# Fourier-layer network with a token stage: the head's product on 32x64 tiles, four PSUM bank pairs that change roles, last layer in half-y units

## The chip, the cores and the metric

The kernel runs on 8 cores of one Trainium2 chip, each with 8 of the 64 images; no core talks to another. The metric is the device time in microseconds of the slowest core. The trace is of core 7, the slowest of its execution.

## The reference: what is computed

```
h = conv1x1(concat(x, grid), p_w, p_b)            # 64 images of 64x64, 32 channels
for i in range(4):
    x1 = fourier_layer(h, fw[i])                  # rfft2, 12+12 x 12 modes mixed over channels, irfft2
    x1 = relu(conv1x1(x1, w1_w[i], w1_b[i]))
    x1 = conv1x1(x1, w2_w[i], w2_b[i])
    h = h + x1
h = conv1x1(relu(conv1x1(h, q1_w, q1_b)), q2_w, q2_b)   # 4 hidden values, then 1
# then two token stages on the 64x64 result of each image:
# attention with layernorm, and a top-2 mixture of 8 experts, each added to h
```

## The kernel before, in words

The state is held as a spectrum of 24 x 12 modes for 32 channels. The real image is made only where the ReLU needs it, and what follows the ReLU is linear, so each layer's share of the head can be added up by itself: w2 of the layer and q1 are multiplied once (`t.a_rep`), and the head's product (`q_product`, L678) multiplies the ReLU's output r by it. For that the weights hold, for each channel, its 4 head values times an identity over y (`eye`); GpSimd spreads them and splits them into f16 high and low parts (`q_split`, L356 to L361). Most products are in f16, as high x high, high x low and low x high.

A layer l runs on TensorE (PE) in this order, from the loop at the end of the tensor block:
- `d_product` (L691): the spectrum along x of the last layer's r; `lift` (L546): w2 onto it, in six parts of 32x32 tiles; VectorE adds it to the state (L1015, L1017), and ScalarE (L901) and VectorE (L1020) place the sum as weights.
- `mix` (L577): 9 groups of 8 f32 matmuls on 128x64 tiles, each copied out by ScalarE (L904) or VectorE (L1027); `to_channels` (L587): 18 transposes, combined by ScalarE (L909) and VectorE (L1035).
- `w1_mix` (L599, L602): the channel product w1 in four quarters, each split into high and low by ScalarE (L912) and VectorE (L1045).
- `t_product` (L616), the inverse transform along x, split by L886 (high, ScalarE) and L999 (low, VectorE); `u_product` (L640), along y: 12 matmuls on 32x128 tiles, for 4 channels of all y; there are 8 such units n, and for each L929 (ScalarE, the ReLU and the high half) and L1062 (VectorE, the low half) write r. `g_product` (L656) turns r back along y, behind each unit.
- The head's product of layer l - 1 is cut into 16 pieces of 6 matmuls, (n, i), and `fill(count)` puts them at five places of layer l: 2 ahead of `d_product`, 1 behind `lift`, 2 ahead of `w1_mix`, 5 behind it, 6 behind the first `t_product`. The last layer has no next one: its product for n - 1 stands behind unit n.

PSUM has eight banks with fixed names: T, U and G are pairs, Q0 and Q1 single. The sums of the head's product stand in Q0 and Q1, which the odd units of u use too, so ScalarE copies the sums out behind the first split of t (L921), ahead of unit 1, and GpSimd adds them to `head_acc` (L374). Behind the loop VectorE adds the last layer's sums, ScalarE takes the ReLU, L757 multiplies by q2, and the token stages follow.

## Time and profile before

| | us |
|---|---|
| time, median of the 2 runs | 272.97 (271.59 to 274.34) |
| the profiled execution | 272.97 |
| its span on core 7 | 271.2 |
| TensorE busy, matmuls | 253.2 |
| VectorE busy | 149.0 |
| ScalarE busy | 117.1 |
| GpSimd busy | 112.0 |

The profiled execution is timed as a whole; its span goes from the first to the last instruction of the slowest core, and 1.8 us lie around it. Matmuls are pipelined: a matmul's own time is its way through the array, and the distance from one start to the next is what it costs. Layer 1's own work goes from 58.5 to 109.6 us, layer 2's to 160.7; the two are alike within 0.1 us, and layer 3 stands 102.22 us behind layer 1 at the start of its mixing.

### The profile page before, as it was taken

The numbers are of one execution on the slowest core, as the hardware profiler recorded it, in microseconds if no ns is written. First come the engines' busy times: TensorE is split into PE (matmuls) and PEld (weight loads), VectorE is DVE, ScalarE is ACT, GpSimd is POOL, SyncE is SP. The second block draws the span as 40 slices with busy tenths as digits, with TensorE's granted clock in tenths as the row PEclk, the third lists the DMA queues.
The fourth block names the chain that finished last, engine by engine and source line by source line (L and its number), as shares of the span: only waits on it lengthen the run. The fifth ranks groups of instructions, "written<-read, shape, count | busy, mean of one in ns | idle before, by whom it ended". The sixth has DMA issues, their size and how long they took to land.

```text
span 271.2 us, 8171 instructions; the slowest of 8 cores (267.2 to 271.2 us)
## 1 busy us (share of the span) xinstructions
PE 253.2 (93%) x3583; PEld 172.1 (63%) x3583; DVE 149.0 (55%) x358; ACT 117.1 (43%) x225; POOL 112.0 (41%) x95
## 2 busy tenths in 40 slices
PE   8877999999999999999999999999999988999892
PEld 4577855557987565788865557987444355475461
DVE  6241638755343477363318754443465477678784
ACT  2152338744342687253238754442444350551230
POOL 6000089630694466019314630599930024172312
PEclk9995999999999999999999999999999998999998
DMA  6999800000550000001600000000000000000000
GB/s 167 301 227 361 293 16 2 4 2 5 164 186 2 2 2 2 2 2 45 265 0 4 4 2 5 0 4 2 0 2 2 0 0 2 0 2 1 0 0 19
DMA packets 3368, 14.27 MB, mean 53 GB/s; under 512 B 905, under 2 KB 1094, under 8 KB 3206
## 3 DMA queue, kind: packets, MB, share of 16 engines
q1 hardware_dynamic: 3248, 13.67, 16.2%
q8 instruction: 28, 0.46, 0.7%
q10 hardware_dynamic: 86, 0.09, 0.2%
q14 instruction: 6, 0.05, 0.1%
HBM read 13.63 MB, written 0.13 MB: 51 GB/s over the span
## 4 chain that ended last, share of the span: by engine, by line
PE 82%; DVE 7%; ACT 4%; DMA 3%; issue 2%; POOL 1%; ACTq 0%; DVEq 0%
PE bank_q L678 15%; PE bank_u L640 8%; PE bank_q L640 6%; PE bank_g L577 6%; PE bank_g L656 5%; PE bank_t L616 5%; PE bank_u L577 4%; PE bank_q L481 4%; DMA pack_rows<-in_rows 3%; PE bank_t L577 3%; PE bank_t L691 2%; PE bank_t L599 2%; PE bank_g L640 2%; ACT s_block_diagonal L901 2%; PE bank_g L846 2%
## 5 line engine op out<-in xcount | busy, mean ns | idle before, releaser
L356 POOL TENSOR_TENSOR q_full<-pack_rest,q_w_spread 128x2048 f32<-128x2048 f32 x4 | 14.9, 3716 | 56.3 <-ACT q_w_spread L915 30.2
L1062 DVE SCALAR_TENSOR_TENSOR r_l<-bank_u,r_h 128x512 f16<-128x512 f32 x32 | 20.6, 685 | 22.7 <-ACT r_h L929 22.7
L678 PE MATMUL bank_q<-r_h,q_h 64*128 64x512 f16 x128 | 30.2, 378 | 0.0
L678 PE MATMUL bank_q<-r_l,q_h 64*128 64x512 f16 x128 | 30.1, 376 | 0.0
L678 PE MATMUL bank_q<-r_h,q_l 64*128 64x512 f16 x128 | 30.1, 376 | 0.0
L999 DVE TENSOR_TENSOR t_l<-bank_t,t_h 128x1024 f16<-128x1024 f32 x16 | 19.6, 1225 | 15.6 <-ACT t_h L886 14.2
L929 ACT ACTIVATE r_h<-bank_u 128x512 f16<-128x512 f32 x32 | 17.4, 595 | 18.3 <-PE bank_u L640 18.3
L481 PE MATMUL bank_q<-zeros 128*128 128x512 f16 x79 | 23.9, 434 | 0.9 <-DVE zeros L988 0.9
L886 ACT ACTIVATE t_h<-bank_t 128x1024 f16<-128x1024 f32 x16 | 16.5, 1029 | 11.8 <-PE bank_t L616 11.8
L656 PEld LDWEIGHTS bank_g<-pack_half,r_h 128*128 128x128 f16 x384 | 15.8, 96 | 7.4 <-issue 3.8
L431 POOL TENSOR_TENSOR s_block_diagonal<-s_block_diagonal,minus_half 128x2 f32<-128x2 f32 x8 | 5.6, 694 | 33.9 <-DVE s_block_diagonal L1110 33.8
L656 PE MATMUL bank_g<-pack_half,r_l 128*128 128x48 f16 x192 | 17.5, 183 | 1.7 <-DVE r_l L1062 1.3
L656 PE MATMUL bank_g<-pack_half,r_h 128*128 128x48 f16 x384 | 18.7, 184 | 0.2
L368 POOL TENSOR_TENSOR gs_l<-mode_products,gs_h 128x384 f16<-128x384 f32 x18 | 18.0, 999 | 1.4
L1062 DVE SCALAR_TENSOR_TENSOR r_l<-bank_q,r_h 128x512 f16<-128x512 f32 x24 | 15.4, 684 | 4.0 <-ACT r_h L929 4.0
L577 PE MATMUL bank_g<-mode_weights,s_block_diagonal 128*64 128x64 f32 x256 | 16.3, 284 | 1.4 <-ACT s_block_diagonal L901 1.4
L577 PEld LDWEIGHTS bank_g<-mode_weights,s_block_diagonal 128*64 128x64 f32 x256 | 15.4, 208 | 3.2 <-ACT s_block_diagonal L901 3.2
L901 ACT ACTIVATE s_block_diagonal<-s_spectrum 32x384 f32<-32x384 f32 x24 | 12.9, 536 | 10.2 <-DVE s_spectrum L1017 5.9
L640 PE MATMUL bank_u<-t_h,pack_half 32*128 32x512 f16 x128 | 16.6, 377 | 0.0
L656 PEld LDWEIGHTS bank_g<-pack_half,r_l 128*128 128x128 f16 x192 | 15.0, 96 | 2.3 <-DVE r_l L1062 2.3
L361 POOL TENSOR_TENSOR q_l<-q_full,q_h 128x2048 f16<-128x2048 f32 x4 | 16.3, 4074 | 0.3
L577 PE MATMUL bank_u<-mode_weights,s_block_diagonal 128*64 128x64 f32 x192 | 13.5, 284 | 2.9 <-issue 2.9
(273 smaller groups left out, 588.1 us busy)
## 6 DMA issues: line engine op xcount, KB each, us to landing
mode_weights<-in_w_modes SPq DMA_DIRECT2D x12, 768.0 KB, 11.1
mode_weights<-in_split SPq DMA_DIRECT2D x1, 2024.0 KB, 8.5
pack_rest<-in_rest SPq DMA_DIRECT2D x1, 559.5 KB, 14.8
head_acc<-in_x_head SPq DMA_DIRECT2D x4, 128.0 KB, 12.8
pack_half<-in_half SPq DMA_DIRECT2D x1, 312.0 KB, 15.6
pack_token<-in_token SPq DMA_DIRECT2D x1, 298.0 KB, 19.8
pack_fwd<-in_fwd SPq DMA_DIRECT2D x1, 160.0 KB, 3.0
pack_first<-in_first SPq DMA_DIRECT2D x1, 134.0 KB, 2.8
```

Of the source, the lines that this page charges most:

```text
L361: P.tensor_tensor(t.q[1][:, l % 2], t.q_full[:], t.q[0][:, l % 2], ALU.subtract).then_inc(q_rdy, 1)
L368: P.tensor_tensor(y_spectrum(t, 1, n), t.g_full[n % 2], y_spectrum(t, 0, n), ALU.subtract).then_inc(gp_low, 1)
L481: mm(bank, t.zeros[:].broadcast_to((128, 128)), t.zeros[:].broadcast_to((128, COLS)), start=True, stop=True)
L577: last = mm(o[:, :, j], t.s_bd[:, g, j, :, 2 * x3 + p], t.modes[l % 2][:, g, j, 2 * x3 + p], start=True, stop=True)
L640: last = mm(u_banks(l, n)[i], c["inv_y_" + b][own, 128 * k:128 * k + 128], t.t1[a][own, n // 2 % 2, k], start=(step == 0), stop=(step == 5))
L656: last = mm(o, t.r[a][:, n, i, 128 * q:128 * q + 128], c["fwd_y_" + b], start=(a == 0 and b == "h"), stop=(a == 1))
L678: last = mm(QB[h], t.q[b][half, l % 2, 2 * n + i].rearrange("p m y -> p (m y)"), t.r[a][half, n, i], start=(first and i == 0 and step == 0 ...
L886: A(t.t1[0][:, n % 2].rearrange("p k (b x) -> p k b x", x=S), T[:].rearrange("p (b k x) -> p k b x", k=2, x=S), cp).then_inc(t_high, 1)
L901: A(placed(t, g, k), spread(t, g, k), cp).then_inc(bd_act, 1)
L929: A(t.r[0][:, n, h], u_banks(l, n)[h], ACT.Relu).then_inc(r_high, 1)
L999: V.tensor_tensor(t.t1[1][:, n % 2].rearrange("p k (b x) -> p k b x", x=S), T[:].rearrange("p (b k x) -> p k b x", k=2, x=S), t.t1[0][:, n ...
L1062: V.scalar_tensor_tensor(t.r[1][:, n, h], u_banks(l, n)[h], 0.0, t.r[0][:, n, h], ALU.max, ALU.subtract).then_inc(r_low, 1)
```

## The change

The sums' layout changes. Before, a head matmul had 64 rows (2 channels x 32 y) and 128 columns (4 head values x 32 y). Now a unit's r has rows of 2 channels x 4 quarters of y, each quarter of y of two channels on 32 partitions (`YQ, Y16 = 4, 16`), so a head matmul has 32 rows and 64 columns (4 head values x 16 y). A quarter writes into a bank of its own, the two channel pairs i into the lower and the upper 64 partitions of it, and `head_fold` on GpSimd, behind the splitting of the token weights, brings both together. The inverse and forward tables along y are ordered to match, and `q_full` and `t.q` are half as wide.

- The eight banks are four pairs, a to d, and `ROLES` says for each layer which pair holds t, the even u units, g and the odd u units. The head's product of layer l goes into the four banks that are the odd and the g pair of layer l + 1. The lift, the mixing (now in rotation over four banks), the transposes and w1 of a layer use the other two pairs. Lift is ordered by group, its third group waits for the first one's sum, and w1's third and fourth quarter wait for the split of the first and second.
- `fill` puts whole n, 24 matmuls each: 2, 1, 1, then 1 in the middle of `w1_mix`, 1 behind it, 2 behind the first `t_product`.
- VectorE copies the four sum banks into `head_sums` (L1155 of the new kernel) in layer 1 and adds them in layers 2 and 3 (L1158); two stand behind the first low half of t, one behind each of the first two units. ScalarE no longer copies sums, and GpSimd no longer adds them by layer.
- In the last layer a unit is 8 channels by half of y: u on 64x128 tiles with a table of its own (`pack_last`, 256 KB, loaded behind the token constants), and the head's product for two units at once on 64x64 tiles (`q_product_last`), behind every second unit.
- The small product for the token stage (wv1, wo1) moves from behind `t_product` into the transposes.

```diff
--- before.py
+++ after.py
...
-    t.q = [sb(f"q_{i}", [128, 2, OP, MID, Y32], f16) for i in "hl"]
-    t.q_full = sb("q_full", [128, OP, MID, Y32])
+    t.q = [sb(f"q_{i}", [128, 2, OP, MID, Y16], f16) for i in "hl"]
+    t.q_full = sb("q_full", [128, OP, MID, Y16])
+    t.q_last = [sb(f"q_last_{i}", [128, OG, MID, Y16], f16) for i in "hl"]
     t.acc = sb("head_acc", [128, 2, COLS])
+    t.sums = sb("head_sums", [128, YQ, COLS])
...
-        T, U, G = (ctx.enter_context(nc.psum_tensor("bank_" + n, [128, 2 * COLS], f32)) for n in "tug")
-        Q0, Q1 = (ctx.enter_context(nc.psum_tensor("bank_" + n, [128, COLS], f32)) for n in ("q0", "q1"))
...
-        LEFT, RIGHT, LIFTED = (T0, T1, U0), (G0, G1, U1), (G, U, T)
-        MIX = (RIGHT, LEFT, RIGHT)
...
+        pairs = [ctx.enter_context(nc.psum_tensor(f"banks_{n}", [128, 2 * COLS], f32)) for n in "abcd"]
+        halves = [(x[:, 0:COLS], x[:, COLS:2 * COLS]) for x in pairs]
+        ROLES = [(0, 1, 2, 3), (3, 2, 0, 1), (1, 0, 3, 2), (2, 3, 1, 0)]
+        def t_pair(l):
+            return pairs[ROLES[l][0]]
+        def t_banks(l):
+            return halves[ROLES[l][0]]
+        def even_banks(l):
+            return halves[ROLES[l][1]]
+        def g_banks(l):
+            return halves[ROLES[l][2]]
+        def odd_banks(l):
+            return halves[ROLES[l][3]]
+        def q_banks(l):
+            return odd_banks(l + 1) + g_banks(l + 1)
+        def d_bank(l, g):
+            return (t_banks(l) + even_banks(l))[g]
+        def lift_pair(l, g):
+            return pairs[ROLES[l][g % 2]]
+        def mix_bank(l, n):
+            return (even_banks(l) + t_banks(l))[n % 4]
+        def turned(l, g, k):
+            n = GROUPS - 4 + (2 * k + g if g < 2 else k)
+            return mix_bank(l, n)
...
+                for h in range(2):
+                    for m in range(MID):
+                        at = 64 * h + Y16 * m
+                        sp.dma_start(t.acc[at:at + Y16].rearrange("p h n -> p (h n)"), d["x_head"][Y16 * h:Y16 * h + Y16]).then_inc(ld_img, 16)
...
+                sp.dma_start(t.pack["last"][:], d["last"]).then_inc(ld_last, 16)
...
-                def head_share(l):
-                    for h in range(2):
-                        pool.wait_ge(q_out, 2 * (l - 1) + h + 1)
-                        pool.wait_ge(acc_rdy, 2 * l)
-                        P.tensor_tensor(t.acc[:, h], t.acc[:, h], t.q_sum[:, h], ALU.add).then_inc(acc_rdy, 1)
+                def head_fold():
+                    pool.wait_ge(q_out, YQ * (L - 1))
+                    pool.wait_ge(s_add, L * KYG)
+                    P.tensor_copy(t.crossed[0:64], t.sums[64:128, 0:2]).then_inc(fold_step, 1)
+                    P.tensor_copy(t.crossed[64:128], t.sums[0:64, 2:4]).then_inc(fold_step, 1)
+                    pool.wait_ge(acc_rdy, 2)
+                    P.tensor_tensor(t.acc[0:64], t.acc[0:64], t.sums[0:64, 0:2], ALU.add).then_inc(fold_step, 1)
+                    P.tensor_tensor(t.acc[64:128], t.acc[64:128], t.sums[64:128, 2:4], ALU.add).then_inc(fold_step, 1)
+                    pool.wait_ge(fold_step, 4)
+                    P.tensor_tensor(t.acc[:], t.acc[:], t.crossed, ALU.add).then_inc(acc_rdy, 1)
...
                         pe.wait_ge(d_sb[g], l)
-                        if g == 1:
-                            pe.wait_ge(d_sb[2], l)
+                        if g < 2:
+                            pe.wait_ge(d_sb[g + 1], l)
+                    if g == 2:
+                        pe.wait_ge(s_add, l * KYG + 1)
...
-                    for g, a in ((0, 0), (1, 0), (0, 1), (2, 0), (1, 1), (2, 1)):
+                    for g, a in ((0, 0), (0, 1), (1, 0), (1, 1), (2, 0), (2, 1)):
...
-                    if g == 1:
-                        pe.wait_ge(s_add, (l + 1) * KYG)
                     for x3 in range(KX3):
-                        if g == 0 and x3 == 2:
+                        n = g * KX3 + x3
+                        if n == 0:
 
                             pe.wait_ge(s_add, l * KYG + 2)
-                        if g == 2:
-                            products_copied(pe, l, x3)
+                        if n == 2:
+                            pe.wait_ge(s_add, (l + 1) * KYG)
+                        if n >= 4:
+                            products_copied(pe, l, n - 4)
...
-                    if q == 3:
-                        pe.wait_ge(y_low, l * PAIRS + 1)
+                    if q >= 2:
+                        pe.wait_ge(y_low, l * PAIRS + q - 1)
+                    if l == L - 1 and q == 1:
+                        pe.wait_ge(wvo_sb, 2)
...
-                    elif n == 1 and l < L - 1:
-                        pe.wait_ge(q_out, 2 * l)
                     elif n == 1:
-                        pe.wait_ge(wvo_sb, 2)
+                        pe.wait_ge(q_out, YQ * (l - 1) + 2)
...
-                            own = slice(32 * (2 * (n % 2) + i), 32 * (2 * (n % 2) + i) + 32)
-                            last = mm(u_banks(l, n)[i], c["inv_y_" + b][own, 128 * k:128 * k + 128], t.t1[a][own, n // 2 % 2, k], start=(step == 0), stop=(step == 5))
+                            if l < L - 1:
+                                own = slice(32 * (2 * (n % 2) + i), 32 * (2 * (n % 2) + i) + 32)
+                                w = c["inv_y_" + b][own, 128 * k:128 * k + 128]
+                            else:
+                                own = slice(64 * i, 64 * i + 64)
+                                w = c["inv_q_" + b][own, 128 * (2 * k + n % 2):128 * (2 * k + n % 2) + 128]
+                            last = mm(u_banks(l, n)[i], w, t.t1[a][own, n // 2 % 2, k], start=(step == 0), stop=(step == 5))
...
+                    elif l > 0:
+                        pe.wait_ge(q_out, YQ * (l - 1) + 3 + n)
...
-                def q_product(l, n, pairs=(0, 1)):
-                    first, final = n == 0 and l < L - 1, n == OG - 1 and l != L - 2
-                    last_unit = l * OG + n == UNITS - 1
+                def q_product(l, n):
                     if n == 0:
                         pe.wait_ge(q_rdy, 2 * l + 2)
-                    pe.wait_ge(r_low, 2 * (l * OG + (n if l == L - 1 else OG - 1) + (0 if last_unit else 1)))
-                    if last_unit:
-                        pe.wait_ge(r_high, 2 * UNITS)
-                    for i in pairs:
+                        pe.wait_ge(r_low, 2 * (l * OG + OG - 1))
+                    if n == OG - 1:
+                        pe.wait_ge(r_low, 2 * (l + 1) * OG)
+                    for step, (a, b) in enumerate(((0, 0), (0, 1), (1, 0))):
+                        for y in range(YQ):
+                            own = slice(32 * y, 32 * y + 32)
+                            for i in range(2):
+                                last = mm(q_banks(l)[y][64 * i:64 * i + 64], t.q[b][own, l % 2, 2 * n + i].rearrange("p m y -> p (m y)"), t.r[a][own, n, i],
+                                          start=(n == 0 and step == 0), stop=(n == OG - 1 and step == 2))
+                    last.then_inc(q_ps, 1)
...
+                def q_product_last(p):
+                    at = 2 * ((L - 1) * OG + 2 * p)
+                    final = p == OG // 2 - 1
+                    if p == 0:
+                        pe.wait_ge(q_rdy, 2 * L)
+                        pe.wait_ge(q_out, YQ * (L - 1))
+                    pe.wait_ge(r_high if final else r_low, at + 4)
+                    for i in range(2):
                         for step, (a, b) in enumerate(((0, 0), (0, 1), (1, 0))):
-                            if last_unit and a == 1:
-                                pe.wait_ge(r_low, 2 * (l * OG + n) + i + 1)
-                            for h in range(2):
-                                half = slice(64 * h, 64 * h + 64)
-                                last = mm(QB[h], t.q[b][half, l % 2, 2 * n + i].rearrange("p m y -> p (m y)"), t.r[a][half, n, i],
-                                          start=(first and i == 0 and step == 0), stop=(final and i == 1 and step == 2))
-                    if 1 in pairs:
-                        last.then_inc(q_ps, 1)
...
-                    share = iter([(n, h) for n in range(OG) for h in range(2)])
-                    def fill(count):
-                        for _ in range(count):
+                    share = iter(range(OG))
+                    def fill(count, first=0):
+                        for _ in range(count if l > 0 else first):
                             if l > 0:
-                                n, h = next(share)
-                                q_product(l - 1, n, (h,))
+                                q_product(l - 1, next(share))
...
 
                     if l > 0:
                         fill(2)
                         for g in range(KYG):
                             d_product(l, g)
                     lift(l)
-                    fill(LIFT_FILL)
+                    fill(1, 1)
                     for g in range(KYG):
                         mix(l, g)
...
-                    if l > 0:
-                        fill(2)
+                    fill(1)
...
                     for q in range(PAIRS):
+                        if q == 2:
+                            fill(1)
                         w1_mix(l, q)
...
-                    fill(5)
+                    fill(1, 5)
                     t_product(l, 0)
...
-                    fill(6)
+                    fill(2, 6)
                     for n in range(OG):
                         u_product(l, n)
                         if n % 2 == 0 and n // 2 + 1 < OG // 2:
                             t_product(l, n // 2 + 1)
                         if n >= 1 and l < L - 1:
                             g_product(l, n - 1)
-                        if n >= 1 and l == L - 1:
-                            q_product(l, n - 1)
+                        if n >= 2 and n % 2 == 0 and l == L - 1:
+                            q_product_last(n // 2 - 1)
...
-                q_product(L - 1, OG - 1)
+                q_product_last(OG // 2 - 1)
...
-                    if 0 < l < L - 1:
-                        act.wait_ge(q_ps, l * OG)
-                        for h in range(2):
-                            A(t.q_sum[:, h], QB[h], cp).then_inc(q_out, 1)
...
+                    def head_sum_out(y):
+                        dve.wait_ge(q_ps, l * OG)
+                        if l == 1:
+                            V.tensor_copy(t.sums[:, y], q_banks(0)[y]).then_inc(q_out, 1)
+                        else:
+                            dve.wait_ge(q_out, YQ * (l - 2) + y + 1)
+                            V.tensor_tensor(t.sums[:, y], t.sums[:, y], q_banks(l - 1)[y], ALU.add).then_inc(q_out, 1)
+                    if l > 0:
+                        head_sum_out(0)
+                        head_sum_out(1)
...
+                        if l > 0 and n < 2:
+                            head_sum_out(2 + n)
...
-                dve.wait_ge(q_ps, UNITS)
-                dve.wait_ge(acc_rdy, 2 * (L - 1))
+                dve.wait_ge(q_ps, (L - 1) * OG + OG // 2)
+                dve.wait_ge(acc_rdy, 3)
```

On TensorE, ahead of the first mixing of layer 1: the lift (L546 before, L619 now) and the filler behind it (L678 and L763). Before:

```order
L546 MATMUL bank_g<-d_spectrum,pack_rest 32x96
L549 MATMUL bank_g<-pack_rows 32x96
L546 MATMUL bank_g<-d_spectrum,pack_rest 32x96 x7
L546 MATMUL bank_u<-d_spectrum,pack_rest 32x96 x8
L546 MATMUL bank_g<-d_spectrum,pack_rest 32x96 x8
L546 MATMUL bank_t<-d_spectrum,pack_rest 32x96 x8
L546 MATMUL bank_u<-d_spectrum,pack_rest 32x96 x8
L546 MATMUL bank_t<-d_spectrum,pack_rest 32x96 x8
L678 MATMUL bank_q<-r_h,q_h 128x512 x2
L678 MATMUL bank_q<-r_h,q_l 128x512 x2
L678 MATMUL bank_q<-r_l,q_h 128x512 x2
L577 MATMUL bank_g<-mode_weights,s_block_diagonal 64x2x32 x16
```

Now:

```order
L619 MATMUL banks_d<-d_spectrum,pack_rest 32x96
L622 MATMUL banks_d<-pack_rows 32x96
L619 MATMUL banks_d<-d_spectrum,pack_rest 32x96 x15
L619 MATMUL banks_c<-d_spectrum,pack_rest 32x96 x16
L619 MATMUL banks_d<-d_spectrum,pack_rest 32x96 x16
L763 MATMUL banks_b<-r_h,q_h 64x512 x4
L763 MATMUL banks_a<-r_h,q_h 64x512 x4
L763 MATMUL banks_b<-r_h,q_l 64x512 x4
L763 MATMUL banks_a<-r_h,q_l 64x512 x4
L763 MATMUL banks_b<-r_l,q_h 64x512 x4
L763 MATMUL banks_a<-r_l,q_h 64x512 x4
L652 MATMUL banks_c<-mode_weights,s_block_diagonal 64x2x32 x16
```

The six parts of the lift have become three groups, each complete before the next begins, and the filler has twice the matmuls on half the width, in rounds of 8 over four banks.

On TensorE, from the last quarter of w1 to the t product of layer 1 (L599, L602, L616 before; L684, L687, L701 now). Before; four more groups like the last three rows follow, and then L616:

```order
L599 MATMUL bank_g<-pack_rest,y_spectrum 128x32x2 x5
L599 MATMUL bank_t<-pack_rest,y_spectrum 128x32x2
L602 MATMUL bank_t<-pack_rows 128x32
L599 MATMUL bank_t<-pack_rest,y_spectrum 128x32x2 x5
L678 MATMUL bank_q<-r_h,q_h 128x512 x2
L678 MATMUL bank_q<-r_h,q_l 128x512 x2
L678 MATMUL bank_q<-r_l,q_h 128x512 x2
```

Now:

```order
L684 MATMUL banks_c<-pack_rest,y_spectrum 128x32x2
L687 MATMUL banks_c<-pack_rows 128x32
L684 MATMUL banks_c<-pack_rest,y_spectrum 128x32x2 x5
L763 MATMUL banks_b<-r_h,q_h 64x512 x4
L763 MATMUL banks_a<-r_h,q_h 64x512 x4
L763 MATMUL banks_b<-r_h,q_l 64x512 x4
L763 MATMUL banks_a<-r_h,q_l 64x512 x4
L763 MATMUL banks_b<-r_l,q_h 64x512 x4
L763 MATMUL banks_a<-r_l,q_h 64x512 x4
L701 MATMUL banks_d<-pack_half,y_split_h 128x128 x4
L701 MATMUL banks_d<-pack_half,y_split_l 128x128 x2
```

Five pieces of 6 matmuls have become one unit of 24.

On VectorE, behind the last split of w1 in layer 1: the low half of t (L999 before, L1092 now) and the low halves of r (L1062, L1167). Before:

```order
L1045 TENSOR_TENSOR y_split_l<-bank_t,y_split_h 128x32x12
L999 TENSOR_TENSOR t1_l<-bank_t,t1_h 128x1024
L1062 SCALAR_TENSOR_TENSOR r_l<-bank_u,r_h 128x512 x2
L999 TENSOR_TENSOR t1_l<-bank_t,t1_h 128x1024
L1062 SCALAR_TENSOR_TENSOR r_l<-bank_q0,r_h 128x512
L1062 SCALAR_TENSOR_TENSOR r_l<-bank_q1,r_h 128x512
L1062 SCALAR_TENSOR_TENSOR r_l<-bank_u,r_h 128x512 x2
```

Now:

```order
L1146 TENSOR_TENSOR y_split_l<-banks_c,y_split_h 128x32x12
L1092 TENSOR_TENSOR t1_l<-banks_d,t1_h 128x1024
L1155 COPY head_sums<-banks_b 128x512 x2
L1167 SCALAR_TENSOR_TENSOR r_l<-banks_c,r_h 128x512 x2
L1155 COPY head_sums<-banks_a 128x512
L1092 TENSOR_TENSOR t1_l<-banks_d,t1_h 128x1024
L1167 SCALAR_TENSOR_TENSOR r_l<-banks_b,r_h 128x512 x2
L1155 COPY head_sums<-banks_a 128x512
L1167 SCALAR_TENSOR_TENSOR r_l<-banks_c,r_h 128x512 x2
```

Four copies of sums stand in the row: two ahead of the first low halves of r, one behind them and ahead of the second low half of t, one behind the second unit's.

## Rows read from the trace of the kernel before

**Rows 1.** The page's first part, TensorE: busy us (share of the span), instructions.

```profile
PE 253.2 (93%) x3583; PEld 172.1 (63%) x3583; DVE 149.0 (55%) x358; ACT 117.1 (43%) x225; POOL 112.0 (41%) x95
```

**Rows 2.** Window of L678 (busy PE, PEld, clock, DMA) and chain, layer 1.

```profile
81.30:84.50 3.20, 3.20 (x30) 2.07 (x30) 1.00 0.02 5
...
89.40 1.40 PE bank_u L640 x12
90.80 0.78 PE bank_t L616 x24
91.58 1.40 PE bank_q L640 x12
```

**Rows 3.** PE: layer 0's lift (timeline), layer 1's mixing (chain), weight loads (group).

```profile
11.32 0.56 PE L546 MATMUL bank_g<-d_spectrum,pack_lift 128*32 128x96 f32 x16
11.65 0.56 PE L546 MATMUL bank_t<-d_spectrum,pack_lift 128*32 128x96 f32 x15
...
68.20 0.91 PE bank_u L577 x16
...
L577 PEld LDWEIGHTS bank_g<-mode_weights,s_block_diagonal 128*64 128x64 f32 x256 | 15.4, 208 | 3.2 <-ACT s_block_diagonal L901 3.2
```

**Rows 4.** Timeline, layer 1, from the lift to the start of mixing.

```profile
63.71 0.40 PE L546 MATMUL bank_u<-d_spectrum,pack_rest 32*32 32x96 f32 x16 [0.23 <-ACT d_spectrum L895]
...
64.43 0.55 DVE L1017 TENSOR_TENSOR s_spectrum<-s_spectrum,bank_g 128x384 f32<-128x384 f32 x1 [1.81 <-PE bank_g L546]
65.02 0.74 DVE L1020 COPY s_block_diagonal<-s_spectrum 32x384 f32<-32x384 f32 x2
65.79 0.55 DVE L1017 TENSOR_TENSOR s_spectrum<-s_spectrum,bank_u 128x384 f32<-128x384 f32 x1
...
66.16 2.04 PE L577 MATMUL bank_g<-mode_weights,s_block_diagonal 128*64 128x64 f32 x32 [0.28 <-ACT s_block_diagonal L901]
```

**Rows 5.** Timeline and chain, layer 1, from the transposes to the u product.

```profile
77.00 0.62 DVE L1035 TENSOR_TENSOR y_spectrum<-y_spectrum,bank_u 128x192 f32<-128x192 f32 x2
...
77.93 0.33 PE L599 MATMUL bank_t<-pack_rest,y_spectrum 64*128 64x64 f32 x2
...
81.50 3.24 PE bank_q L678 x30
...
85.52 3.88 PE bank_q L678 x35
```

**Rows 6.** Groups: busy us, mean ns | idle before, its releaser.

```profile
L1062 DVE SCALAR_TENSOR_TENSOR r_l<-bank_u,r_h 128x512 f16<-128x512 f32 x32 | 20.6, 685 | 22.7 <-ACT r_h L929 22.7
L999 DVE TENSOR_TENSOR t_l<-bank_t,t_h 128x1024 f16<-128x1024 f32 x16 | 19.6, 1225 | 15.6 <-ACT t_h L886 14.2
...
L929 ACT ACTIVATE r_h<-bank_u 128x512 f16<-128x512 f32 x32 | 17.4, 595 | 18.3 <-PE bank_u L640 18.3
...
L886 ACT ACTIVATE t_h<-bank_t 128x1024 f16<-128x1024 f32 x16 | 16.5, 1029 | 11.8 <-PE bank_t L616 11.8
...
L374 POOL TENSOR_TENSOR head_acc<-head_acc,d_spectrum 128x512 f32<-128x512 f32 x4 | 5.0, 1266 | 15.6 <-ACT d_spectrum L921 15.6
...
L1045 DVE TENSOR_TENSOR y_split_l<-bank_t,y_split_h 128x384 f16<-128x384 f32 x8 | 4.5, 558 | 8.5 <-ACT y_split_h L912 8.5
...
L912 ACT ACTIVATE y_split_h<-bank_t 128x384 f16<-128x384 f32 x8 | 3.9, 491 | 10.5 <-PE bank_t L599 10.5
```

**Rows 7.** Chain of waits in layer 3, timeline of GpSimd, its casting group.

```profile
191.85 1.40 PE bank_u L640 x12
...
213.57 2.75 PE bank_q L678 x24
...
196.60 2.12 POOL L425 TENSOR_TENSOR b2hl<-mode_weights,b2hl 1x1024 f16<-1x1024 f32 x1
...
L359 POOL CAST q_h<-q_full 128x2048 f16<-128x2048 f32 x4 | 7.6, 1890 | 0.3
```

**Rows 8.** Chain of waits, layer 0, ahead of the mixing's third group.

```profile
18.86 2.92 issue
```

243 lines of the change are left out of this document (138 added, 105 removed).

## The prediction

> **What bounds the kernel now.** I read the engines' shares first, then the chain of waits, then for each stage what stands beside TensorE. TensorE (PE) is busy 93% of the span [rows 1], and the chain leaves it for short hand-overs alone, so a stage is worth what TensorE's own queue is worth, until another engine is late. In layers 1 to 3 the head's product of the layer before (L678) is filler: 16 pieces, put where TensorE would wait. A piece is 6 matmuls of 64x128 in pairs: behind the channel product 30 of them, 15 pairs, run in 3.20 us, at a granted clock of 1.00, the 2.4 GHz level [rows 2]. That is 0.215 a pair, and 512 columns at 2.4 GHz are 0.213: two run at once, and they use the whole array. The same twelve matmuls among others take 1.40 us as a stage (L640) and 1.29 as 6 pairs: 0.11 goes at a change of tile shape [rows 2].
>
> **Part 1: the product on 32x64 tiles.** A unit n (4 channels, all y) now needs 24 matmuls instead of 12, of 512 columns each, in rounds of 8 tiles. If the 8 run at once, a round is 0.215 and a unit 3 x 0.215 = 0.65, 0.76 with the change of shape. If two column tiles that share their rows take turns, a round is 0.43 and the unit 1.30 to 1.40, what it costs now. The bounds, by the nearest rows: the lift of layer 0 (L546) has four column tiles of 32 on the same 128 rows, each with moving data of its own. 16 records, which are 8 matmuls, start in 0.33 us [rows 3]. The mixing (L577) needs 0.114 us for 64 columns of f32, so 96 columns are 0.17 and eight in turn 1.37; in 0.33 four must run at once. Against it stands L577 itself: two column tiles of 64, alternating, show no overlap that I can see, 16 records in 0.91 us, 57 ns each [rows 3]. At 57 ns a matmul the unit is 24 x 0.057 = 1.37. I take 0.65, since L546 is the row with distinct data, shared rows and short weights, and in L577 the loads of f32 weights (208 ns a record) may be what fills the time; 1.37 stays as the other end. What a row of the array must be fed is the same too: L546's 8 x 96 columns of 4 bytes in 0.33 us are 9.3 bytes a ns, the new product's 2 x 512 of 2 bytes in 0.215 are 9.5.
>
> The Trainium skill, "TensorEngine Tiling (Array Packing)", Restrictions and Gotchas, says that column tiling excludes fast weight load. That rule speaks against the change, since every weight load of the new product is on a column tile; the trace is split on it (57 ns in L577, 21 in L546), and by it the unit would be the 1.37.
>
> **Part 2: layers 1 and 2, walked through in layer 1.** TensorE's filler falls from 10.6 us (1.40, 0.65, 1.40, 3.24, 3.88 [rows 5], the short ones by the piece) to 1.41 + 3 x 0.76 + 1.41 = 5.1. How much arrives depends on what each piece covered.
> - Start of the layer: two pieces (1.40) become two units (1.41); the wait under them, for the last spectrum's low part, is as before. 0.
> - Lift: group 1 waits for ScalarE's copy (63.71), and the second half of group 0 stands behind it, so its sum starts at 64.43 [rows 4]. Now both halves of group 0 go first, and I put that sum at 63.9. The mixing then also needs the sum of group 1 at its start: 0.57 + 0.74 + 0.55 of VectorE, to 65.85. It started at 66.16: -0.3.
> - Mixing and transposes: four banks in rotation instead of six; a copy out has three further groups of 0.91 to finish [rows 3]. 0.
> - Before the channel product: 1.40 becomes 0.76, but that product needs VectorE's last combination, which ends at 77.62, while the first matmul ran at 77.93 [rows 5]. About -0.15 more: -0.45 so far.
> - In the channel product a unit is put in the middle: 0.76 + 0.1 onto the path. +0.4.
> - Behind it 3.24 become 0.76, and the split of the last quarter shows: 0.49 on ScalarE, 0.56 on VectorE, 0.2 of hand-over [rows 6], 1.25 instead of 3.0. The t product stands at -1.3.
> - Behind the t product 3.88 become 1.41. That covers the high part (1.03); the u product starts at -3.7, and its last third waits for the low part (1.23): -3.5.
> - New waits: VectorE now copies four sum banks of 512 columns, and I price one as L1062's 0.68, same size and out of PSUM [rows 6] (L1017's add of 384 columns in 0.55 would give 0.73 [rows 4]). Two stand ahead of the first low halves: 1.36 behind t_l; the second u product waits for both (+0.2). The third stands ahead of the next t_l, and the first g product waits for it (+0.7), the fourth delays the second g product (+0.35). Behind TensorE's wait stand the r halves of the unit and so ScalarE. From the third unit on VectorE needs some 4.0 us in 5.0 of TensorE and has caught up. +1.15.
> Together -2.35 a layer, and 4.7 for two. ScalarE loses its two sum copies, and POOL its two additions of 1.27 [rows 6]; both ran beside TensorE: 0.
>
> **Part 3: layer 3.** Up to the u product as above, -3.6 (the small product for the tokens moves up, 0.1). Then the old loop runs from 89.6 to 114.1 in layer 1's time (191.85 to 216.32) [rows 7]: 8 x 1.40 + 3 x 0.78 + 8 x 1.35 = 24.3, all TensorE. The new one: u on 64x128 tiles has the shape of t, 8 x 1.29; t 2.3; 4 products of 24 matmuls on 64x64 tiles, four at once, 6 x 0.215 + 0.11 = 1.40 each. That is 18.2. Waits come in: 0.2 and 1.0 (sums ahead of the second t_l), 0.8 (the first product waits for the fourth sum), 0.8 (the third product has no t ahead of it and waits for r_l, 0.59 + 0.59 + 0.68 less the u between), 1.25 (the last product waits for both of ScalarE's last halves, where a whole older product stood before). 4.05, so 22.3 against 24.5: -2.2. Layer 3: -5.8.
> POOL's fold of the sums (five operations of 1024 columns, two copies at L359's 1.89 per 2048, three additions at L374's 1.27 per 512 [rows 6, 7], some 9.5 us) starts after the fourth sum, some 15 us ahead of the end of the loop; POOL itself is free at 198.7 [rows 7] less the halved splits. Covered, by about 5 us; if not, it adds what is over.
>
> **Part 4: layer 0.** The w1 product has two pairs of banks without a filler: its third quarter waits for the first one's split, +0.4. The lift's order and the narrower rotation fall ahead of 21.77, where TensorE waited 2.9 us for mode weights [rows 8]; 0. Eight loads of the image and one of 256 KB come behind the weights that layer 0 waits for; the next are needed 40 us later. 0.
>
> **Sum.** 0.4 - 4.7 - 5.8 = -10.1. The profiled execution took 272.97 (span 271.2), which is also the median of the runs shown: 262.9.
>
> **The rivals.**
> - The column tiles don't overlap (part 1's other end). A unit is 1.40. The layer's start is 1.3 later, the lift's filler another 0.5, the middle of w1 1.5, and the sums' waits come on top of a loop that gained nothing: +1.4 a layer, +2.3 in layer 3 with a last product of 2.7 behind the wait of 1.25, +0.4: 278.5. It decides from a unit of about 1.2 us. For it L577's 57 ns, against it L546's 0.33. Chance 0.08.
> - VectorE does not catch up: all four sums (2.7 us) stay in each layer instead of 1.15, three times 1.55: 267.5. For it, that it is the queue everything in the loop passes; against it the idle time in [rows 6]. Chance 0.17.
> - The sums hide, a copy waits for nothing that TensorE wants: 3 x 1.15 less: 259.4. For it, that my walk lines up every wait; against it, that t_l is already late by program order. Chance 0.1.
> - The forecast, 262.9: 0.65.
>
> **How the numbers follow.** A measurement of this kernel tells about 2% (5.5 us) from no change. Faster by more than that is below 267.5: the forecast, the better case and half of the late VectorE, with a little off for what I overlooked: 0.82. Within 2%: 0.13. Slower: the first rival lies right on the bound, 0.05. The range goes from 258.5 to 268.5: both cases beside the forecast, and of the slower one nothing, since the bound of 1.37 has only 0.08.
>
> **What would show it.** A filler unit of 24 matmuls in 0.65 to 0.76 us; the first u product of layers 1 and 2 some 19.8 us behind the start of the mixing instead of 23.2 (66.16 to 89.40); idle time of TensorE ahead of the second u and the first two g products with VectorE as releaser; layer 3's loop at 22.3 us; layer 0 within 0.5 us. Wrong is it if the unit takes over 1 us, if POOL's fold releases the head's sum, or if ScalarE's d copies wait for sums.

## The result, and the profile after

The changed kernel takes 270.6 us (median of 40 runs, 266.8 to 278.3), the kernel before 272.5 beside it. The ratio is 0.989, with a 95% interval of 0.987 to 0.992: about 1.1% faster, where 3.7% was predicted (262.9), and outside the predicted range of 258.5 to 268.5. In some runs of either kernel one die is disturbed (a lower clock, some per cent more time), and every ratio, and every time from the experiments on, is of the other runs alone: of after these are 21 of the 40, with a median of 269.6 us (266.8 to 270.7). The profiled execution took 270.67.

First the page of after, TensorE's busy time and the clock that it was granted, then all cores:

```profile
PE 244.5 (91%) x3873; PEld 164.2 (61%) x3873; DVE 156.1 (58%) x371; ACT 115.4 (43%) x221; POOL 95.8 (36%) x96
...
PEclk9995956999899999999999999799999997999998
```

```profile
core 0: 268.8 us, clock 0.945
core 1: 261.0 us, clock 0.975
core 2: 267.2 us, clock 0.959
core 3: 265.0 us, clock 0.963
core 4: 265.7 us, clock 0.945
core 5: 263.7 us, clock 0.972
core 6: 260.7 us, clock 0.982
core 7: 263.9 us, clock 0.971
```

TensorE is busy 8.7 us less than in [rows 1]. But the cores now differ by 8 us, and a core with a lower clock is a later core. In the profiled execution of before they lay between 267.2 and 271.2, with clocks of 0.977 to 0.989. Over those 21 runs of after with 8 cores each, the span is 2.2 us shorter for each 0.01 more of clock (correlation -0.93). The time of a run is that of its slowest core, so the question has two halves: did the tiles do what was predicted, and why did the clock fall?

**The tiles did.** Timeline of core 5, layer 1, behind the t product (L763 is the head's product, four instructions a row):

```profile
85.96 0.41 PE L763 MATMUL banks_b<-r_h,q_h 32*64 32x512 f16 x4
85.97 0.41 PE L763 MATMUL banks_a<-r_h,q_h 32*64 32x512 f16 x4
...
86.20 0.38 PE L763 MATMUL banks_b<-r_h,q_l 32*64 32x512 f16 x4
...
86.63 0.38 PE L763 MATMUL banks_b<-r_h,q_h 32*64 32x512 f16 x4
...
87.39 1.04 PE L730 MATMUL banks_c<-t_h,pack_half 32*128 32x512 f16 x8
88.27 1.28 DVE L1155 COPY head_sums<-banks_b 128x512 f32<-128x512 f32 x2
...
91.62 0.22 PE L749 MATMUL banks_a<-pack_half,r_h 128*128 128x48 f16 x2 [0.43 <-DVE head_sums L1155]
```

Eight matmuls start together and the next eight 0.22 us later. A unit of 24 is 0.67 (85.96 to 86.63), two are 1.43 with the change of shape. The last row is the predicted new wait: the first image product waits for VectorE's copy of a sum bank.

The next table lays stages side by side, from the first matmul of one stage to that of the next (the last stage ends with the first matmul of the next layer, or of what follows the loop): layer 1 of core 7 before and core 5 after, layer 3 of the same two, each at a granted clock of 1.00 there.

| us | before, layer 1 | after | before, layer 3 | after |
|---|---|---|---|---|
| d product to lift | 3.16 | 3.16 | 3.16 | 3.16 |
| lift to mixing | 3.19 | **3.76** | 3.17 | **3.76** |
| mixing to channel product | 11.77 | 11.51 | 11.77 | 12.02 |
| channel to t product | 6.59 | 5.89 | 6.59 | 5.89 |
| t to u product | 4.82 | **2.21** | 5.04 | **2.21** |
| u product to end of layer | 21.60 | 22.33 | 25.58 | 23.60 |
| all | 51.13 | 48.86 | 55.31 | 50.65 |

**The clock did not stay.** Windows of after in layer 0, from the end of the channel product into the u products, core 0 and then core 6 (us; busy PE, PEld, DVE, ACT, POOL, each with its instructions; granted clock; DMA):

```profile
core 0: us, PE busy (x) PEld busy (x) DVE busy (x) ACT busy (x) POOL busy (x), PEclk, DMA share, GB/s
...
34.20:44.40 10.20, 10.20 (x57) 5.54 (x57) 2.54 (x4) 2.03 (x4) 5.15 (x3) 0.50 0.02 4
...
core 6: us, PE busy (x) PEld busy (x) DVE busy (x) ACT busy (x) POOL busy (x), PEclk, DMA share, GB/s
...
31.50:39.70 8.20, 8.20 (x93) 4.39 (x93) 3.61 (x7) 3.87 (x6) 5.15 (x3) 1.00 0.20 75
```

On core 0 TensorE stood for 10.2 us at the 1.2 GHz level; from the start of the channel product to the first image product it took 17.2 us, on core 6, at 2.4 GHz, 12.5. From the start of the channel product to the start of layer 1 the cores of after need 30.5 us with no low stretch there and 32.1, 33.7 and 35.2 with one of 3.4, 6.8 and 10.2. Six of the eight cores have a low stretch that begins between 29 and 46 us, 41 us of them together; before two had one, 6.8 us together. And at the starts of layers 1 to 3 (d product, lift, first mixing) the 8 cores of after have 13 low stretches of 3.4 us, those of before none.

Each of the two places has a new idle time of TensorE. First layer 0 (core 6; the channel product with its new wait for a pair of banks), then the lift of layer 1 (core 2). On these two cores the clock stays at 1.00 behind it, so they show the idle time and not the fall:

```profile
28.53 0.66 PE L684 MATMUL banks_b<-pack_rest,y_spectrum 64*128 64x64 f32 x7
28.88 0.56 DVE L1146 TENSOR_TENSOR y_split_l<-banks_a,y_split_h 128x384 f16<-128x384 f32 x1 [1.49 <-ACT y_split_h L1010]
...
29.58 0.45 PE L684 MATMUL banks_a<-pack_rest,y_spectrum 64*128 64x64 f32 x4 [0.39 <-DVE y_split_l L1146]
```

```profile
66.83 0.40 PE L619 MATMUL banks_d<-d_spectrum,pack_rest 32*32 32x96 f32 x16
...
67.61 0.21 PEld L619 LDWEIGHTS banks_d<-d_spectrum,pack_rest 32*32 32x32 f32 x16 [0.48 <-issue]
67.64 0.40 PE L619 MATMUL banks_d<-d_spectrum,pack_rest 32*32 32x96 f32 x16 [0.29 <-PE banks_d L619]
...
67.82 0.40 PE L619 MATMUL banks_c<-d_spectrum,pack_rest 32*32 32x96 f32 x16
68.15 0.56 DVE L1107 TENSOR_TENSOR s_spectrum<-s_spectrum,banks_d 128x384 f32<-128x384 f32 x1 [1.68 <-PE banks_d L619]
68.42 0.21 PEld L619 LDWEIGHTS banks_c<-d_spectrum,pack_rest 32*32 32x32 f32 x16 [0.42 <-issue]
68.45 0.40 PE L619 MATMUL banks_c<-d_spectrum,pack_rest 32*32 32x96 f32 x16 [0.23 <-PE banks_c L619]
...
68.86 0.40 PE L619 MATMUL banks_d<-d_spectrum,pack_rest 32*32 32x96 f32 x16
...
69.48 0.40 PE L619 MATMUL banks_d<-d_spectrum,pack_rest 32*32 32x96 f32 x16 [0.23 <-PE banks_d L619]
69.52 0.56 DVE L1107 TENSOR_TENSOR s_spectrum<-s_spectrum,banks_c 128x384 f32<-128x384 f32 x1
```

In layer 0 the quarter at 29.58 waits 0.39 us for VectorE's split of the first one. Every core has this wait. On core 0 it is

```profile
32.74 0.45 PE L684 MATMUL banks_a<-pack_rest,y_spectrum 64*128 64x64 f32 x4 [0.39 <-DVE y_split_l L1146]
```

and the clock falls 1.5 us later, at 34.2; on the six cores where it falls it does so 0.9 to 3.1 us behind this row, on cores 1 and 6 not at all. In the lift each second half waits until its own first half has left the array (the weight loads, PEld, stand idle 0.48 and 0.42 us), and since the halves of one group now follow one another, nothing stands in between. The lift's last half starts 2.65 us behind its first; the whole takes about 3.05 us instead of some 2.1.

**Theories.** Theory 1: tiles and walk are right, but two new idle places of TensorE let the clock fall, and that took most of the gain. Theory 2: the clock falls for a reason further ahead (the wait for the mode weights at 20 us, which before has too). Theory 3: the gain went into queue waits, VectorE's sums above all, and the clock is beside the point.

### The profile page after: what moved, and what is told of

It reads as the page before. It is cut to its first block, busy times and chain, and to the rows that moved or that the text cites. A ratio compares the mean times of both kernels' runs of the same rounds, so it can differ in the third digit from the quotient of the medians.

```text
span 268.8 us, 8758 instructions; the slowest of 8 cores (260.7 to 268.8 us)
## 1 busy us (share of the span) xinstructions
PE 244.5 (91%) x3873; PEld 164.2 (61%) x3873; DVE 156.1 (58%) x371; ACT 115.4 (43%) x221; POOL 95.8 (36%) x96
## 4 chain that ended last, share of the span: by engine, by line
PE 80%; DVE 11%; ACT 4%; issue 3%; POOL 1%; DVEq 0%
PE banks_d L550 4%; PE banks_b L730 4%; DVE r_l L1167 4%; PE banks_a L730 4%; PE banks_c L730 4%; PE banks_b L652 3%; PE banks_d L730 3%; PE banks_d L652 3%; PE banks_c L652 3%; PE banks_a L652 3%; PE banks_b L550 3%; PE banks_b L782 2%; ACT r_h L1022 2%; PE banks_b L763 2%; PE banks_d L749 2%
## 5 line engine op out<-in xcount | busy, mean ns | idle before, releaser
L410 POOL TENSOR_TENSOR q_full<-pack_rest,q_w_spread 128x1024 f32<-128x1024 f32 x3 | 6.0, 1995 | 45.8 <-ACT q_w_spread L1013 32.1
L999 ACT ACTIVATE s_block_diagonal<-s_spectrum 32x384 f32<-32x384 f32 x24 | 12.9, 536 | 9.6 <-DVE s_spectrum L1107 5.5
L550 PE MATMUL banks_b<-zeros 128*128 128x512 f16 x54 | 15.0, 409 | 0.0
L1167 DVE SCALAR_TENSOR_TENSOR r_l<-banks_b,r_h 128x512 f16<-128x512 f32 x16 | 10.3, 686 | 7.2 <-ACT r_h L1022 7.2
L1167 DVE SCALAR_TENSOR_TENSOR r_l<-banks_a,r_h 128x512 f16<-128x512 f32 x16 | 10.3, 686 | 6.4 <-ACT r_h L1022 6.2
L652 PE MATMUL banks_b<-mode_weights,s_block_diagonal 128*64 128x64 f32 x144 | 9.9, 288 | 2.7 <-issue 2.7
L1167 DVE SCALAR_TENSOR_TENSOR r_l<-banks_c,r_h 128x512 f16<-128x512 f32 x16 | 10.3, 686 | 3.1 <-ACT r_h L1022 3.0
L550 PE MATMUL banks_d<-zeros 128*128 128x512 f16 x25 | 11.1, 588 | 0.9 <-DVE zeros L1081 0.9
L1167 DVE SCALAR_TENSOR_TENSOR r_l<-banks_d,r_h 128x512 f16<-128x512 f32 x16 | 10.3, 685 | 1.5 <-ACT r_h L1022 1.3
L652 PE MATMUL banks_a<-mode_weights,s_block_diagonal 128*64 128x64 f32 x144 | 9.4, 288 | 0.0
L652 PE MATMUL banks_c<-mode_weights,s_block_diagonal 128*64 128x64 f32 x144 | 9.3, 294 | 0.0
L652 PE MATMUL banks_d<-mode_weights,s_block_diagonal 128*64 128x64 f32 x144 | 9.3, 288 | 0.0
```

The costliest lines, as they stand in the source:

```text
L410: P.tensor_tensor(t.q_full[:], c["eye"][:, None, None, :].broadcast_to((128, OP, MID, Y16)), t.a_rep[:, :, l, :, None].broadcast_to((128, ...
L550: mm(bank, t.zeros[:].broadcast_to((128, 128)), t.zeros[:].broadcast_to((128, COLS)), start=True, stop=True)
L652: last = mm(o[:, :, j], t.s_bd[:, g, j, :, 2 * x3 + p], t.modes[l % 2][:, g, j, 2 * x3 + p], start=True, stop=True)
L999: A(placed(t, g, k), spread(t, g, k), cp).then_inc(bd_act, 1)
L1167: V.scalar_tensor_tensor(t.r[1][:, n, h], u_banks(l, n)[h], 0.0, t.r[0][:, n, h], ALU.max, ALU.subtract).then_inc(r_low, 1)
```

## The experiments

**1. Fill the idle place in layer 0.** Nothing but two products of zeros of 512 columns in layer 0 (the helper's second number):

```diff
                     for q in range(PAIRS):
                         if q == 2:
-                            fill(1)
+                            fill(1, 2)
```

> The changed kernel with two products of zeros put on TensorE in layer 0 ahead of the third quarter of the channel product, where it stands idle for 0.39 us. Theory 1 (the clock): the mechanism of the change works, but the new idle places let the granted clock fall to the 1.2 GHz level; in layer 0 that stretch lies at 31 to 44 us on 6 of 8 cores and costs up to 5 us on the slowest. If this idle place is what starts it, the stretch goes on most cores, spans fall by 1 to 3 us, and the time is some 268 to 269 instead of 270.6; the two products themselves cost about 0.1. Theory 2 (the clock falls for a reason that lies ahead of it, the wait for the mode weights at about 20 us): the stretch stays and the time is 270.6 to 271. Theory 3 (the missing gain is queue waits, the clock is beside the point): 270.6 as well, and the spans do not follow the clock.

Measured: 266.0 us (265.1 to 267.2), ratio 0.982 (0.978 to 0.985). None of the 8 profiled cores has a low stretch between 29 and 46 us. The same place and the window behind it, core 0:

```profile
27.79 0.61 PE L550 MATMUL banks_d<-zeros 128*128 128x512 f16 x2
...
28.32 0.45 PE L684 MATMUL banks_a<-pack_rest,y_spectrum 64*128 64x64 f32 x4
```

```profile
30.20:38.50 8.30, 8.30 (x95) 4.44 (x93) 3.71 (x7) 3.87 (x6) 5.15 (x3) 1.00 0.46 159
```

The zeros end and the third quarter starts at once. From the channel product to layer 1 every core now needs 30.7 us, 4.6 less than core 0 of after and 2.2 less in the mean of the eight. More useless work, and 3.5 us less time than the 269.6 of after (by the two ratios to the kernel before, 0.989 and 0.982, it is 2.1): theory 1, in the order of what it had priced. The layer starts still have 13 low stretches.

**2. The same zeros elsewhere.** `fill(1, 5)` behind the channel product becomes `fill(1, 7)`, and the idle place stays.

> The changed kernel with the same two further products of zeros in layer 0, but behind the channel product (seven in place of five) and not in its idle place. It tells whether the place matters or only that TensorE is given more to do. If the idle place ahead of the third quarter lets the clock fall, nothing is gained: 270.6 to 271.2, and the stretch at the lower clock between 29 and 44 us stays on most cores. If any further work there does it, 266 to 267, as with the two in the idle place (266.04).

Measured: 270.2 us (268.5 to 271.5), ratio 0.993 (0.989 to 0.996), with low stretches between 29 and 46 us on 6 of 8 cores. So more work for TensorE behind the channel product does not keep the clock. These zeros start 2.6 us or more behind the wait, and on three cores the clock has fallen before the first of them runs; whether zeros ahead of the third quarter help because they fill the gap, or as any further work there would, this run does not separate.

**3. The kernel before with the two-pair channel product alone.**

```diff
-            return (T, U, G)[q % 3][:]
+            return (T, U)[q % 2][:]
...
-                    if q == 3:
-                        pe.wait_ge(y_low, l * PAIRS + 1)
+                    if q >= 2:
+                        pe.wait_ge(y_low, l * PAIRS + q - 1)
```

> The kernel before with one part of the change alone: the quarters of the channel product alternate between two pairs of banks, so that the third waits for the first one's split and the fourth for the second one's. No filler is put there. By the trace of after in layer 0, where it has no filler either, the product then takes 0.57 us more: 4 x 0.57 = +2.3 at an unchanged clock, 275 against 272.5. Theory 1 (idle time makes the clock fall): on top of that, stretches at the lower clock appear in the channel product of the layers, in layer 0 above all, so +3 to +7, up to 279. Theory 2 or 3: +2.3 or less, with the clock of the kernel before (0.977 to 0.989 a core).

Measured: 277.9 us in two runs (276.5 and 279.3) against 271.2 of before, +6.8. Timeline and windows of core 4, layer 0:

```profile
29.74 0.45 PE L599 MATMUL bank_t<-pack_rest,y_spectrum 64*128 64x64 f32 x4 [0.39 <-DVE y_split_l L1045]
```

```profile
31.00:41.20 10.20, 10.20 (x57) 5.23 (x57) 2.54 (x4) 2.26 (x4) 7.06 (x3) 0.50 0.23 83
```

The same 0.39 us wait, then 10.2 us at half the clock. Seven of the 8 cores have a low stretch that starts between 28 and 32 us. In layer 3 the same wait is followed by a low stretch on four cores, in layers 1 and 2 on none of the eight, though it is there each time (channel to t product 7.15 us instead of 6.59). Core 4, layer 3:

```profile
186.34 0.45 PE L599 MATMUL bank_t<-pack_rest,y_spectrum 64*128 64x64 f32 x4 [0.39 <-DVE y_split_l L1045]
```

The clock falls there at 188.0. So the wait alone does not decide; what else it takes stays open. The queue's part is 4 x 0.6 = 2.4, close to what was expected. In the profile a low stretch of 10.2 us costs 4.7 more (35.2 us from the channel product to layer 1, 30.5 on core 2, which has none) and the one in layer 3 costs 1.7; so the rest of the 6.8 is put down to the clock, but with two runs it is not divided further.

**4. The lift's order alone, in the kernel before.** `((0, 0), (1, 0), (0, 1), (2, 0), (1, 1), (2, 1))` becomes `((0, 0), (0, 1), (1, 0), (1, 1), (2, 0), (2, 1))`.

> The kernel before with another part of the change alone: the lift's halves in the order (0,0) (0,1) (1,0) (1,1) (2,0) (2,1), its three groups still in three pairs of banks. The prediction put this order at 0.3 us less a layer. By the trace of after, each second half then waits for its own first half with nothing between: the mixing starts 0.4 to 0.6 us later in each of layers 1 to 3, +1.2 to +1.8, and if idle time there lets the clock fall, low stretches of 3.4 us at 60 to 70, 113 to 120 and 162 to 170 us appear that the kernel before has not, with 0.7 us more each: 273 to 275 against 271.6. If the low stretches come from elsewhere in the change: +1.2 to +1.8 and no such stretch.

Measured: ratio 1.015 (1.009 to 1.021), 277.0 against 271.9, so +5 (+4 by the ratio): more than expected. The mixing starts 3.5 us behind the lift's start, with a low stretch up to 4.2. There are 12 low stretches at the layer starts of the 8 cores, where before had none. Core 4, layer 1:

```profile
60.82 0.40 PE L546 MATMUL bank_g<-d_spectrum,pack_rest 32*32 32x96 f32 x16 [0.29 <-PE bank_g L546]
...
62.45 0.40 PE L546 MATMUL bank_t<-d_spectrum,pack_rest 32*32 32x96 f32 x16 [0.35 <-PE bank_t L546]
```

```profile
60.00:63.70 3.70, 2.82 (x110) 1.56 (x108) 2.20 (x6) 1.97 (x4) 0.00 (x0) 1.00 0.00 0
63.70:67.10 3.40, 3.40 (x62) 3.40 (x64) 2.02 (x5) 2.52 (x6) 0.00 (x0) 0.50 0.03 5
```

So each of the two parts makes low stretches of its own, each in its own place. The queue's part, 3 x 0.35 = 1.0, and the stretches at the layer starts, by theory 1's 0.7 each, do not make up 5. Part of the rest lies in layer 0: its channel product starts 2.0 us later than in before (means of the 8 cores, 29.1 against 27.0), and ahead of 29 us there are more low stretches (8 against 4). One execution of each is compared here, and whether the order of layer 0's lift does that I did not separate.

**5. The lift's order in the changed kernel.**

```diff
-                    for g, a in ((0, 0), (0, 1), (1, 0), (1, 1), (2, 0), (2, 1)):
+                    for g, a in ((0, 0), (1, 0), (0, 1), (1, 1), (2, 0)):
...
                     lift(l)
                     fill(1, 1)
+                    lift_part(l, 2, 1)
```

> The changed kernel with the lift in the order of groups and halves (0,0) (1,0) (0,1) (1,1) (2,0), the filler, (2,1). In the changed kernel the lift takes TensorE 3.05 us instead of 2.14, since each second half waits until its own first half has left the array (0.42 to 0.48 us idle three times) and nothing stands between them; the mixing starts 3.76 us behind the lift's start instead of 3.18. Theory 1 (this idle time both costs the lift and lets the clock fall): the mixing starts 0.25 to 0.3 us earlier on cores at a granted clock of 1.00, and the stretches at the lower clock in the lift of layers 1 to 3 become rarer, together 1 to 3 us, 268 to 269.5. Theory 3 (queue waits alone): 3 x 0.3, so 269.7, with as many low stretches as now. Rival: the mixing waits for VectorE's sums and copies anyway, no gain, 270.6.

Measured: 267.2 us in two runs (ratio 0.986, 0.977 to 0.994, too wide to part this from 0.989). The profile is of another execution (270.6 us), but its stages can be read: mixing 3.6 behind the lift, 4 low stretches at the layer starts instead of 13. Layer 0's stayed, on all 8 cores.

**6. Zeros in the lift, its order kept.** With the edit of 1, and ahead of each second half in layers 1 to 3 two products of zeros of 320 columns in free columns of the lift's bank.

```diff
+                    if a == 1 and l > 0:
+                        for _ in range(2):
+                            mm(lift_pair(l, g)[:, 2 * KSLAB:COLS], t.zeros[:].broadcast_to((128, 128)), t.zeros[:].broadcast_to((128, COLS - 2 * KSLAB)), start=True, stop=True)
```

> The changed kernel with the two products of zeros in the idle place of layer 0's channel product, and in layers 1 to 3 two products of zeros of 320 columns (about 0.27 us) ahead of each second half of the lift, where TensorE waits 0.42 to 0.48 us for its own first half. The order of the lift stays. If idle time in the lift is what lets the clock fall at the start of layers 1 to 3 (13 stretches of 3.4 us on 8 cores in the changed kernel, each 0.7 us), these go, and the time is 265 to 265.5 beside 266.04 with the first edit alone. If they come from something else (the wait for the last spectrum's low part ahead of it), they stay and the time is 266 or a little more, as the zeros may lengthen the lift by 0.1 each.

Measured: 265.8 us, ratio 0.975 (0.970 to 0.979). No core has a low stretch at a layer start: 0 instead of 13, though the mixing starts 3.9 us behind the lift, later than without zeros. In both new places the low stretches go when TensorE is kept busy. The time is within 0.3 of experiment 1's (by the ratios, 0.982 and 0.975, it is 1.9 less): what the clock gives back, the zeros partly cost.

**7. Both edits together** (1 and 5).

> The changed kernel with both edits: two products of zeros in the idle place of layer 0's channel product, and the lift's halves in the order (0,0) (1,0) (0,1) (1,1) (2,0), filler, (2,1). In the run of the lift's order alone the mixing started 3.6 us behind the lift instead of 3.8 (medians over the cores), with fewer low stretches there. Beside the 266.04 of the first edit: 3 x 0.2 from the queue and some 0.5 from the clock, 265 us. If the two edits do not add up, 266.

Measured: 264.7 us (264.5 to 265.8), ratio 0.972 (0.968 to 0.975), faster than both kernels. Its fastest and its slowest core, of clocks between 0.974 and 0.995:

```profile
core 0: 257.8 us, clock 0.995
...
core 4: 262.8 us, clock 0.974
```

One low stretch is left at the layer starts. The clocks are back where those of before lay, and the cores 5 us apart instead of 8.

**8. The price of the sums.** The changed kernel, in `head_sum_out` (L1155, L1158), leaves out the sums of layers 0 to 2 but for 8 of 512 columns, so its result is not the reference's; GpSimd zeroes `head_sums` once at the start:

```diff
-                            V.tensor_copy(t.sums[:, y], q_banks(0)[y])
+                            V.tensor_copy(t.sums[:, y, 0:8], q_banks(0)[y][:, 0:8])
```

and the same for the addition.

> The changed kernel with VectorE copying and adding only 8 of the 512 columns of each sum bank of the head (the sums of layers 0 to 2 are thus left out but for those columns), which takes nearly all of the 0.68 us a bank out of VectorE's queue; POOL zeroes the sums once at the start. It prices the waits that the prediction put at 1.15 us a layer, 3.45 in all. By the trace of after only 0.6 to 0.7 us a layer show (the first image product 4.2 us behind the start of the first u product instead of 3.6, and 0.1 later on), so I expect 2 us less, 268.5 to 269. If the prediction's price was right 267.2; if the sums hide, 270.6. If VectorE is what keeps the kernel from its gain (the prediction's first rival but one), 4 us or more less.

Measured: 267.6 us in two runs (266.4 and 268.7), too uncertain to judge by. The stages say it: from the first u product of layers 1 and 2 to the first image product 3.7 us instead of 4.2, in the loop of layer 3 22.7 instead of 23.6 (medians over the cores). 0.5 + 0.5 + 0.9 = 1.9 us for all sums, where 3.45 was predicted. The sums thus cost less than was booked for them; theory 3 would need them to cost the missing 7 us on top.

**9. One column tile after the other,** on top of the two edits of 7: the loop over the column tile `i` goes outside those over `step` and `y`.

> The version of 264.8 us (two products of zeros in layer 0's channel product, the lift's halves interleaved) with the 24 matmuls of each unit of the head's product in another order: first the 12 on one column tile, then the 12 on the other, so that only four tiles on different rows stand beside each other in the queue. It measures what the overlap of two column tiles is worth. If they overlap as the trace shows (eight matmuls of 512 columns in 0.22 us) and the order makes it, a unit now takes 6 x 0.22 = 1.3 us instead of 0.66; three of the eight units of a layer stand where TensorE would wait anyway, the others cost 0.6 each: 3 layers x 5 x 0.6 = +9 at most, +5 if the waits behind the t product absorb part: 270 to 274. If the order does not matter (the array takes matmuls past one another), 264.8.

Measured: 265.0 us, ratio 0.975 (0.971 to 0.980), no difference that the intervals show. Core 0, layer 1, behind the t product:

```profile
81.16 0.40 PE L763 MATMUL banks_b<-r_h,q_h 32*64 32x512 f16 x2
81.17 0.40 PE L763 MATMUL banks_a<-r_h,q_h 32*64 32x512 f16 x2
81.20 0.40 PE L763 MATMUL banks_b<-r_h,q_h 32*64 32x512 f16 x2
...
81.40 0.38 PE L763 MATMUL banks_b<-r_h,q_l 32*64 32x512 f16 x2
```

In the program the first column tile's q_l and r_l products stand between the two groups of q_h, and yet all eight q_h start ahead of any q_l, the second four 0.03 to 0.04 us behind the first. A unit is again 0.67 (81.16 to 81.83).

## Why the prediction was wrong

- **Part 1, the unit, held:** 0.67 and 1.43 for two, against 0.65 and 1.41. Neither L577's 57 ns nor the rival at 278.5 came up. The Trainium skill, "TensorEngine Tiling (Array Packing)", Restrictions, says that column tiling gives up fast weight load. Whatever the loads cost, they did not show here: on core 5 four of them take 0.11 to 0.12 us, beside the 0.22 us of matmuls.
- **Part 2, the walk, came out right in its total by two misses that cancel.** A layer was put at -2.35 and is -2.27 at a clock of 1.00. "Lift: -0.3" failed: +0.57. I had moved the halves' order in VectorE's time and forgotten that a second half waits for its first half to leave the array (0.4 us, three times in a row). The first sum started 1.32 us behind the lift's start instead of 1.46, a gain of 0.14, not 0.5. (The step also adds up to 65.76, not 65.85.) The rest was better than priced: up to the u product -3.0 (predicted -3.5) in spite of the lift, and the sums cost 0.73 where 1.15 was booked (the three waits named there add up to 1.25). The first u product comes 19.6 us behind the start of the mixing; 19.8 was predicted, 23.2 it was.
- **Part 3, layer 3: -4.66 instead of -5.8.** The loop was right in total (-1.98 against -2.2), not in each wait. The miss lies ahead of it: -2.68 up to the u product instead of -3.6, of it 0.6 in the lift (as above, 0.9 against the step) and 0.25 in the transposes, where nothing had been booked beyond the 0.1 for the tokens' product. On core 0 the product at 208.36 had waited 1.97 for ScalarE and VectorE (0.8 had been put there), the last 1.13 (1.25). Chain of waits:

```profile
206.39 0.59 ACT r_h L1022
...
207.01 1.30 DVE r_l L1167 x2
...
208.36 1.49 PE banks_b L782 x24
...
211.29 1.08 ACT r_h L1022 x2
...
212.42 1.52 PE banks_b L782 x24
213.94 0.02 issue
213.96 0.43 DVE head_acc L1183
```

  GpSimd's fold does not appear: VectorE's addition, which needs it, starts 0.02 us behind the last product.
- **Part 4, layer 0: "+0.4" failed as a price of the wait.** The wait itself costs 0.60 (channel to t product 6.14 on core 6 against 5.54 on core 3 before), but the place was priced as a queue wait alone. With the clock it costs 4.7 us more on the slowest core (35.2 against 30.5 up to layer 1). In the sum this is the largest miss. That layer 0 stays within 0.5 us is wrong even on a core that keeps its clock.
- **The sum had no term for the clock.** All terms were read at a granted clock of 1.00 and added up as if it stayed there, while the change puts TensorE idle in two places. The profiled executions add up: the slowest core of after (0) is 2.4 us ahead of that of before (7). Up to the start of layer 1 it is +5.8 (the sum had +0.4): 4.7 from the low stretch, 0.6 from the wait, and 0.5 ahead of the channel product, where the sum had nothing. Layers 1 and 2 are -3.8 (-4.7) and layer 3 is -4.4 (-5.8), with a low stretch at the start of layers 1 and 3; behind the loop nothing changed. Mending both places (experiment 7) brings 4.9 us, from 269.6 to 264.7. There the stages at a clock of 1.00 are +0.7 in layer 0 from the channel product on, -4.9 in layers 1 and 2 and -4.8 in layer 3, -9.0 in all against the -10.1 of the sum; the ratio of 0.972 is -7.7, and the 1.3 between the two I did not trace.

The Trainium skill, "TensorE: Matmul & The Clock Gate", HAM oscillation, says that idle time of TensorE between groups of matmuls can make its clock swing between the two levels; its section on a second failure mode puts this down to short but frequent gaps. The trace agrees that idle time far shorter than a stage can do it: on core 0 TensorE is busy for 3.41 of the 3.80 us from 30.4, the rest is the 0.39 us wait, and 10.2 us at half the clock follow. The gaps that the Trainium skill describes there come in every iteration, this one once in a layer. That rule would have been one to weigh against the "+0.4".

What stays open: why the low stretch in layer 0 lasts 3.4 us on one core, 10.2 on another and does not come on two; why the same wait in experiment 3 is followed by none in layers 1 and 2; the part of experiment 4's 5 us that lies ahead of layer 0's channel product; and the low stretches at about 20 us, where TensorE waits for mode weights in both kernels. None was tried by itself.

## What to carry to other kernels

A wait that is put into TensorE's queue is not priced by its length alone. Look at whether TensorE is kept busy around it, and book the low stretch that may follow: two small products of zeros in a gap of 0.4 us were worth 2 to 3.5 us here. Behind the same gap in layers 1 and 2 (experiment 3) the clock stayed, so it takes a trace to tell. On several cores the time is that of the slowest, so a clock that falls on some cores is paid in full; read the clock of every core ahead of any stage. And a second half that waits for a first half's drain needs other work in between, which an order that looks tidier takes away.

## What was not expected of the hardware

- After the 0.39 us wait the granted clock fell for up to 10.2 us, in the changed kernel on 6 of 8 cores and with that wait alone in the old kernel on 7 of 8; with the wait filled by zeros on none. In the old kernel it fell behind the same wait of layer 3 on 4 of 8 cores and of layers 1 and 2 on none.
- Eight 32x64 tiles (four of rows, two of columns) run at once, 0.22 us for eight matmuls of 512 columns. Matmuls for different tiles start out of program order: with one column tile's twelve ahead of the other's, the second tile's start 0.03 to 0.04 us behind the first's, and the unit stays at 0.67.
- A group of 16 records of 32x32 tiles starts within some 0.2 us, but the group that waits for its end starts 0.63 us behind it (67.82 to 68.45).
